# Attention and a two-expert mixture on 8 cores: a slot table instead of scattered rows, five staged chunks and eleven converted ones in groups

## What was changed

- Instead of the scatter, LayerNorm's rows are stored as they are (`xn`). VectorE builds one-hot matrices during attention, 32 matmuls turn them into a table with the token index (`tid`) and the weight (`wslot`) of every slot, and GpSimd gathers each block's rows by it.
- A block's result is scaled by `wslot` at its eviction, now in f32, and an indirect DMA adds it to the rows of the output, into which the projection has put x + attention. The last loop is gone.
- Chunks 0 to 4 are staged: they land in `wnext` a block ahead and VectorE copies each to `wck` for every block (128 x 4096 bf16). Chunks 5 to 15 are converted (22 DMAs) and loaded in groups of 3, 2, 3 and 3. GpSimd's issues are placed by the count of chunks done.
- The projection has four `xin` buffers instead of two, the first four filled during attention.
- In attention s1 comes behind s2 and av, and the q/k matmuls and their evictions are spread over more steps.

```diff
-NALT = 4
-NPAIR = (NCK - NALT) // 2
+NALT = 5
+GROUP = ((5, 3), (8, 2), (10, 3), (13, 3))
+NXI = 4
+NV = 5
...
-    wodd = [at(f"wodd{c}", [128, 4096], BF16, (140 + 8 * c) * K) for c in range(NALT)]
-    wpair = [at(f"wpair{i}", [128, 8192], BF16, (113, 81, 32, 48, 65, 97)[i] * K) for i in range(NPAIR)]
+    wnext = [at(f"wnext{c}", [128, 4096], BF16, (140, 148, 156, 164, 180)[c] * K) for c in range(NALT)]
+    wgrp = [at(f"wgrp{i}", [128, 4096 * n], BF16, (40, 113, 65, 89)[i] * K) for i, (_, n) in enumerate(GROUP)]
...
+        def store_xn(tt):
+            e.dma_start(d_xn[tt * 128:(tt + 1) * 128, :], xntok_r[:, tt, :]).then_inc(sm["xnst"], 16)
...
+        e.wait_ge(sm["s1_mm"], 64 * 6)
+        e.wait_ge(sm["s2_mm"], 128 * 6)
+        for tt in range(NXI):
+            load_xin(tt)
...
+            e.wait_ge(sm["pj_ev"], tt + 1)
+            e.dma_start(d_y[tt * 128:(tt + 1) * 128, :], x1o[tt % 2][:, :]).then_inc(s_x1[tt % 2], 16)
+            if tt + NXI < NT:
+                load_xin(tt + NXI)
...
         for u in range(NU):
-            if s1_step(u) is not None:
-                s1(s1_step(u))
             s2(u)
             for a in av_units(u):
                 av(a)
+            if s1_step(u) is not None:
+                s1(s1_step(u))
...
+                if u == 125:
+                    e.wait_ge(sm["route"], R_TAB)
+                    for i in range(2):
+                        for tt in range(NT):
+                            ins = e.matmul(M[:, 0:NV * NB], lo1h[i][:, tt * 128:(tt + 1) * 128],
+                                           hv[i][:, tt * NV * NB:(tt + 1) * NV * NB],
+                                           start=(i == 0 and tt == 0), stop=(i == 1 and tt == NT - 1))
+                    ins.then_inc(sm["tab_mm"])
...
-            if q < 8 and u % 16 == 8:
-                qk_evict(q, u % 128 // 16, M)
+            if q < 8 and u % 16 in (10, 11):
+                qk_evict(q, u % 128 // 16, M, (u % 16 - 10,))
...
+        for c in range(NALT):
+            e.wait_ge(s_w[c], 32)
+            e.tensor_copy(wnext[c][:, :], wck[c][:, :]).then_inc(sm["dup"])
+        spread_block(1)
         for b in range(NB):
             if b + 1 < NB:
-                spread_block(b + 1)
+                for c in range(NALT):
+                    e.wait_ge(s_wnext[c], 32 * (b + 1))
+                    e.wait_ge(sm["f2_mm"], NCK * b + c + 1)
+                    e.tensor_copy(wck[c][:, :], wnext[c][:, :]).then_inc(sm["cp"])
+                if b >= 1:
+                    spread_block(b + 1)
             e.wait_ge(sm["f2_mm"], NCK * (b + 1))
...
-            e.tensor_copy(yo[b % 4][:, :], pg[2 + b % 2][:, :]).then_inc(sm["y_ev"])
-
-        for tt in range(NT):
-            e.wait_ge(s_yf[tt % 3], 32 * (tt // 3 + 1))
...
+            e.tensor_scalar(yo[b % 2][:, :], pg[2 + b % 2][:, :], wslot[:, b:b + 1], None, ALU.mult
+                            ).then_inc(sm["y_ev"])
...
+        def add_block(b):
+
+            e.wait_ge(sm["y_ev"], b + 1)
...
+            e.indirect_dma_start(d_y, bass.IndirectOffsetOnAxis(ap=tid[:, b:b + 1], axis=0),
+                                 yo[b % 2][:, :], None, compute_op=ALU.add).then_inc(sm["yadd"], 16)
...
+        nexts = {2: (0, 0), 3: (0, 1), 4: (1, 0), 5: (1, 1), 6: (2, 0), 7: (2, 1), 9: (3, 0), 10: (3, 1),
+                 12: (4, 0), 13: (4, 1)}
+        groups = {8: 0, 11: 1, 14: 2, 16: 3}
         for b in range(1, NB):
-            for c in range(NALT):
-                if b + 1 < NB:
-                    e.wait_ge(sm["f2_mm"], NCK * (b - 1) + c + 1)
-                    fetch_cast(b + 1, c)
-            for p in range(NPAIR):
-                e.wait_ge(sm["f2_mm"], NCK * (b - 1) + NALT + 2 * p + 2)
-                fetch_pair(b, p)
+            for done in range(1, NCK + 1):
+                e.wait_ge(sm["f2_mm"], NCK * (b - 1) + done)
+                if done in nexts:
+                    if b + 1 < NB:
+                        c, k = nexts[done]
+                        e.wait_ge(sm["cp"], NALT * (b - 1) + c + 1)
+                        fetch_next(b + 1, c, k)
+                elif done in groups:
+                    fetch_group(b, groups[done])
+                elif done == 1:
+                    if b + 2 < NB:
+                        load_block(b + 2)
+                elif b >= 2:
+                    add_block(b - 2)
+        add_block(NB - 2)
+        add_block(NB - 1)
```

More of the change, by code:

```diff
@@ L26 @@
 NCK = 16
-NALT = 4
-NPAIR = (NCK - NALT) // 2
+NALT = 5
+GROUP = ((5, 3), (8, 2), (10, 3), (13, 3))
+NGROUP = 4
+CONVERT = [(g, k) for g, (_, n) in enumerate(GROUP) for k in range(2 * n)]
+NXI = 4
 NCV0 = 6
@@ L59, in build_program @@
              for k in range(2)] for c in range(NALT)]
-    d_wp = [nc.dram_tensor(f"wp_{i}", [E * 128, 8192], F32, kind="ExternalInput").ap() for i in range(NPAIR)]
+    d_wp = [nc.dram_tensor(f"wp_{i}", [E * 128, 4096 * n], F32, kind="ExternalInput").ap()
+            for i, (_, n) in enumerate(GROUP)]
     d_b2 = nc.dram_tensor("b2", [8, 1024], F32, kind="ExternalInput").ap()
@@ L68, in build_program @@
     d_cf = nc.dram_tensor("cf", [128, 128], F32, kind="ExternalInput").ap()
[L69 to L74, removed]
+    d_cs = nc.dram_tensor("cs", [128, 192], F32, kind="ExternalInput").ap()
+    d_y = nc.dram_tensor("y", [S + 128, DM], F32, kind="ExternalOutput").ap()
+    d_xn = nc.dram_tensor("xn", [S + 128, DM], BF16).ap()
+    d_ws = [nc.dram_tensor(f"ws{i}", [E * 128, 4096 * n], BF16).ap() for i, (_, n) in enumerate(GROUP)]
     sb = nc.alloc_sbuf_tensor
@@ L145, in build_program @@
     rbe = at("rbe", [128, NB * 8], F32, RT + 4736)
+    lo1h = [at(f"lo1h{i}", [128, NT * 128], BF16, (148 + 4 * i) * K) for i in range(2)]
+    hv = [at(f"hv{i}", [128, NT * NV * NB], BF16, 156 * K + i * 6656) for i in range(2)]
+    dg = at("dg", [128, NT * (NB + 1)], BF16, 169 * K)
+    hi1h = at("hi1h", [128, NT * NB], BF16, 169 * K + 1280)
+    hilo = at("hilo", [128, 2 * NT], F32, 171 * K + 512)
+    wpart = at("wpart", [128, 3 * NT], BF16, 171 * K + 640)
+    tab = at("tab", [128, NV * NB], F32, RT)
     projb = at("projb", [1, 1024], F32, 188 * K)
@@ L281, in sync_program @@
         load_wqk(3)
+        for tt in range(NT - NXR, NT):
+            e.wait_ge(sm["xn"], tt + 1)
+            store_xn(tt)
         for q in range(4, 8):
@@ L292, in sync_program @@
         for tt in range(NT):
[L293 to L316, removed]
+            e.wait_ge(sm["pj_ev"], tt + 1)
+            e.dma_start(d_y[tt * 128:(tt + 1) * 128, :], x1o[tt % 2][:, :]).then_inc(s_x1[tt % 2], 16)
+            if tt + NXI < NT:
+                load_xin(tt + NXI)
         for i in range(2):
             e.wait_ge(s_x1[i], 16 * (NT // 2))
-        for tt in range(NT):
[L321 to L332, removed]
+        e.wait_ge(sm["dump"], 16 * 6)
+        e.wait_ge(sm["yadd"], 16 * NB)
     def tensor_program(e):
-        e.wait_ge(sm["pre"], 128)
+        e.wait_ge(sm["pre"], 144)
         def v_group(v):
@@ L797, in route_tokens @@
         yield
-        for back, idx in ((1, nidx), (2, nidx2)):
-            ready()
-            done(e.tensor_tensor(rbe[:, back:NB], be[:, back:NB], be[:, 0:NB - back], ALU.is_equal))
-            yield
-            ready()
-            done(e.tensor_scalar(rbe[:, back:NB], rbe[:, back:NB], float(E * 128), None, ALU.mult))
-            yield
-            if back == 2:
-                ready()
-                done(e.memset(rbe[:, 0:2], 0.0))
-                yield
-            else:
-                ready()
-                done(e.memset(rbe[:, 0:1], 0.0))
-                yield
-            ready()
-            done(e.tensor_tensor(rbe[:, 0:NB], fwidx, rbe[:, 0:NB], ALU.add))
-            yield
-            ready()
-            done(e.tensor_copy(idx[:, :], rbe[:, 0:NB]))
-            yield
+        ready()
+        done(e.tensor_tensor(rbe[:, 1:NB], be[:, 1:NB], be[:, 0:NB - 1], ALU.is_equal))
+        yield
+        ready()
+        done(e.tensor_scalar(rbe[:, 1:NB], rbe[:, 1:NB], float(E * 128), None, ALU.mult))
+        yield
+        ready()
+        done(e.memset(rbe[:, 0:1], 0.0))
+        yield
+        ready()
+        done(e.tensor_tensor(rbe[:, 0:NB], fwidx, rbe[:, 0:NB], ALU.add))
+        yield
+        ready()
+        done(e.tensor_copy(nidx[:, :], rbe[:, 0:NB]))
+        yield
         ready()
@@ L829, in route_tokens @@
         yield
-        for oh, fp, pp in ((oh1, fp1, p1), (oh2, fp2, p2)):
+        for oh, fp in ((oh1, fp1), (oh2, fp2)):
             ready()
@@ L836, in route_tokens, with spread @@
             yield
+        for i, (fp, wt) in enumerate(((fp1, wt1), (fp2, wt2))):
+            ge = dg[:, :].rearrange("p (t b) -> p t b", t=NT)
+            one = hi1h[:, :].rearrange("p (t b) -> p t b", t=NT)
+            low = lo1h[i][:, :].rearrange("p (t j) -> p t j", t=NT)
+            val = hv[i][:, :].rearrange("p (t v b) -> p t v b", t=NT, v=NV)
+            hi, lo = hilo[:, 0:NT], hilo[:, NT:2 * NT]
```

(156 more changed lines are left out.)

177 lines of the change are left out of this document (74 added, 103 removed).

## What the kernel has to compute

```python
xn = layernorm(x)                                  # x: 8 x 2048 x 1024
q, k, v = split(xn @ qkv_w.T + qkv_b)              # 16 heads of 64
att = softmax(q @ k.T / 8) @ v                     # over all 2048 keys
att = att @ proj_w.T + proj_b
logits = xn @ gate_w + gate_b                      # 8 experts
w, idx = top_2(logits); w = softmax(w)
ffn = sum over the 2 chosen experts e of
      w_e * (gelu(xn @ w1[e] + b1[e]) @ w2[e] + b2[e])   # w1: 1024 x 4096, w2: 4096 x 1024
out = x + att + ffn
```

## Where the time went without the edit

| | |
|---|---|
| Time, median of 3 runs | 2719.08 us (2679.54 to 2724.45) |
| Profiled execution, slowest core | 2676.8 us |
| TensorE matmuls (PE) busy | 2146.4 us, 80% |
| VectorE (DVE) busy | 862.8 us, 32% |
| ScalarE (ACT) busy | 1154.1 us, 43% |
| GpSimd (POOL) busy | 686.6 us, 26% |
| Packets of the software DMA queue | 286.08 MB, 62.1% of the engines' span |
| Eviction of a block's result, L980 | 39 times, 1225 ns |
| Loads of pairs, L1067 | 234 issues, 991 ns each |

### One profiled run, no edit

The page is one execution under the profiler, slowest core; times in us unless marked ns, Lnnn a source line. Parts: engine busy times, 40 slices in busy tenths (PEclk is TensorE's granted clock), DMA queues, the critical chain, the costliest instruction groups (busy, mean ns, idle before and its releaser), DMA issues.

```text
span 2676.8 us, 55277 instructions; the slowest of 8 cores (2545.7 to 2676.8 us)
## 1 busy us (share of the span) xinstructions
PE 2146.4 (80%) x20538; PEld 1326.1 (50%) x20538; DVE 862.8 (32%) x985; ACT 1154.1 (43%) x2582; POOL 686.6 (26%) x695
## 2 busy tenths in 40 slices
PE   3888708888888899767989989989898888979960
PEld 2324304444444455423666666656566666656640
DVE  4278607777777698311000000000000000000015
ACT  4557607777777788700222323222232232323320
POOL 1200041001111010002443424434344343434323
PEclk9999858899888898888999989999999999999985
DMA  6999969999999999978493580957638383581029
GB/s 200 138 150 149 138 172 123 112 120 113 119 121 109 111 110 111 153 265 216 90 223 92 101 240 21 174 170 145 203 67 236 95 218 97 100 244 22 13 82 303
DMA packets 143518, 379.27 MB, mean 142 GB/s; under 512 B 61865, under 2 KB 62745, under 8 KB 137122
## 3 DMA queue, kind: packets, MB, share of 16 engines
q0 software_dynamic: 109952, 286.08, 62.1%
q1 hardware_dynamic: 28306, 79.43, 9.6%
q10 hardware_dynamic: 5008, 10.22, 1.3%
HBM read 1080.66 MB, written 146.28 MB: 458 GB/s over the span
## 4 chain that ended last, share of the span: by engine, by line
PE 69%; DMA 15%; issue 8%; ACT 5%; DVE 2%; SPq 0%; POOL 0%; ACTq 0%; DVEq 0%; POOLq 0%
PE pg L560 19%; PE pg L574 18%; PE pg L412 12%; DMA wpair<-ws,nidx 10%; PE pg L390 6%; PE pg L423 5%; PE pg L379 4%; ACT prob L652 2%; PE pg L344 2%; DMA xin<-x 2%; DMA xf<-x 2%; PE pg L523 1%; ACT k L621 1%; ACT q L621 1%; DVE mqparts L890 1%
## 5 line engine op out<-in xcount | busy, mean ns | idle before, releaser
L676 ACT ACTIVATE hb<-pg,b1k 128x128 bf16<-128x128 f32 x1248 | 385.4, 364 | 945.8 <-PE pg L560 754.1
L890 DVE TENSOR_REDUCE mqparts<-pg 128x2 f32<-128x1024 f32 x512 | 613.8, 1221 | 261.5 <-PE pg L392 256.9
L652 ACT ACTIVATE prob<-pg 128x512 bf16<-128x512 f32 x1024 | 581.7, 596 | 184.3 <-PE pg L423 93.1
L560 PE MATMUL pg<-xT,wpair 128*128 128x128 bf16 x7488 | 531.8, 224 | 141.5 <-DMA wpair<-ws,nidx 74.7
L560 PEld LDWEIGHTS pg<-xT,wpair 128*128 128x128 bf16 x7488 | 477.9, 101 | 279.5 <-issue 184.5
L412 PE MATMUL pg<-q,k 128*128 128x512 bf16 (+1 forms) x1024 | 425.7, 416 | 180.8 <-ACT prob L652 175.2
L574 PE MATMUL pg<-wpair,hb 128*128 128x512 bf16 x1872 | 500.9, 390 | 8.8 <-issue 8.2
L1067 POOL DMA_INDIRECT wpair<-ws,nidx x234 | 231.9, 991 | 756.0 <-PE pg L574 602.8
L423 PEld LDWEIGHTS pg<-v_sb,prob 128*128 128x128 bf16 x4096 | 250.8, 104 | 110.1 <-issue 47.0
L423 PE MATMUL pg<-v_sb,prob 128*128 128x65 bf16 x4096 | 284.3, 203 | 0.0
L412 PEld LDWEIGHTS pg<-q,k 128*128 128x128 bf16 (+1 forms) x1024 | 101.9, 100 | 342.6 <-issue 335.3
(11 more groups left out here) (127 smaller groups left out, 1449.8 us busy)
## 6 DMA issues: line engine op xcount, KB each, us to landing
ws<-wp POOLq DMA_DIRECT2D x24, 4096.0 KB, 243.0
xd<-zero ACTq DMA_DIRECT2D x1, 9984.0 KB, 236.4
xl<-xd SPq DMA_DIRECT2D x39, 256.0 KB
ys<-yo SPq DMA_DIRECT2D x39, 256.0 KB
xring<-x SPq DMA_DIRECT2D x16, 512.0 KB, 6.4
stg<-wqk SPq DMA_DIRECT2D x16, 512.0 KB, 18.0
xin<-x SPq DMA_DIRECT2D x16, 512.0 KB, 5.3
x<-x1o SPq DMA_DIRECT2D x16, 512.0 KB, 3.1
```

Source lines behind the costliest of these rows:

```text
L560: ins = e.matmul(f1[s % NF1][:, f * BT:(f + 1) * BT], chunk(b, c)[:, f * 1024 + dt * 128:f * 1024 + (dt + 1) * 128], xT[b % 2][:, dt * 128 ...
L652: e.activation(prob[u % NPR][:, :], half(2, u % 2), AF.Exp, bias=0.0, scale=1.0 / 8.0).then_inc(sm["exp"])
L676: e.activation(hb[s % NHB][:, f * BT:(f + 1) * BT], f1[s % NF1][:, f * BT:(f + 1) * BT], AF.Gelu, bias=b1k[:, 2 * s + f:2 * s + f + 1], sc ...
L890: e.reduce_max(parts[:, :, qt, kn], pg[n % 2][:, :].rearrange("p (h c) -> p h c", h=2), AX.X).then_inc(sm["red"])
```

## Timing with the edit

The edit saved 12.5% of the run time.

The changed kernel takes 2362.76 us (median of 4 runs, 2360.36 to 2470.82) against 2721.76 us for the kernel before (4 runs, 2679.54 to 2808.22): ratio 0.8745, 95% interval 0.8656 to 0.8834. The profiled execution of before, 2676.8 us, is one of its fastest; the traces of the two therefore differ by 318 us and not by 359. The experiments with spaced issues, with bursts, and with fill and conversions moved have no ratio of undisturbed runs; of their runs the least disturbed are quoted.

A forecast was written before the change was run, and what follows sets the result against it. Four stages in a row were taken to set the end: LayerNorm and attention, projection, 39 expert blocks, combine. Gains of 79 + 30 + 84 = 193 us off 2719 gave 2526, predicted as 2530 us, range 2450 to 2610.

The forecast's parts named there:

- The last loop: Combine behind the last matmul: its 87 us disappear, 8 us allowed for scaled eviction and one scatter-add; gain 79 us.
- Projection and first block: Projection and first block's weights: four xin buffers and 6 MB of weights in the way instead of 8 give back 30 us.
- Attention: Attention stage: about 20 us of added VectorE work, perhaps given back by evenly placed evictions; fewer conversions change nothing; zero.
- Expert blocks: 39 expert blocks: excess per change of expert falls from about 27 us to 15 us; 7 x 12 = 84 us back.
- Staged chunks once for each expert: At each new expert: 5 + 11 chunk loads instead of 8 + 12, within the estimated 12 us saved per change.
- The way to the other side: Expert blocks: VectorE's copies delay GpSimd, groups arrive late, 198 us more, ending at 2724; no own chance, within 2% 0.04.

## Review

### Why the prediction was too cautious

The change was forecast to take 193 us off (2530 us, range 2450 to 2610). It took off 359 by the medians, 318 between the two traces, and ended at 2362.76 us, below the range. The direction was right. Of the four terms two were about right and two were wrong, and one stage, LayerNorm, was not considered: it took 14 us longer.

**The main cause.** Of 318 us between the traces of core 0, 95 come from attention, where a 78 us standstill of ScalarE and TensorE went away; 136 from the intervals between the expert blocks' evictions, of which 87 in blocks that load nothing new, where TensorE no longer pauses beside runs of GpSimd's indirect issues, and 49 at the seven new experts; 78 from the last loop; and 24 from the projection and the wait for the first block. LayerNorm's stage took 14 us back.

**The last loop, said 79 us: right.** It was 87 us without a matmul, and what is left behind the start of the last eviction is 11.4 us, where 8 were allowed (with 1.24 us for a plain eviction, which took 1.225).

**Projection and first block, said 30 us: nearly right.** The projection went from 109.4 to 88.8 us and the wait up to the first eviction from 56 to 53 us, together 24.

**Attention, said zero: wrong, and the largest miss.** The forecast set VectorE's added work against better placed evictions, and said that fewer conversions change nothing. TensorE's share in one stretch (85% from 600 to 700 us) was taken for the stage, and the slice with TensorE at 0 for lost records. It was a real wait: ScalarE stood 78 us because the rows that GpSimd scatters were still needed, and the scatter waited 222 us for a zero fill of 9984 KB. The fill in turn landed at 357.7 us, together with the last of six conversions of 4096 KB (360.2 us). With the fill issued ahead of LayerNorm in the kernel before, the wait was 36.5 us and attention 39 us shorter. With the six conversions moved behind the scatter as well the wait was gone on every core, and attention took 843 to 859 us on the four cores of one die, against 834 to 849 in the changed kernel and 932 to 950 before. On the other die it took 912 to 928 us, as ScalarE stood for up to 18.6 us at a time while GpSimd made 27 and 14 indirect issues in a row. The Trainium skill says in "DMA: Bandwidth & Descriptors", section "SWDGE vs HWDGE vs iDMA", that only one queue is allocated for the DMAs that GpSimd issues; the trace agrees, as with six conversions ahead, landed by 344 us, the 32 scatters issued by 312 us kept ScalarE waiting until 378.7 us, and with none ahead there was no wait. The other 16 us of attention (94.7 - 78.4) are the balance of what the prediction did discuss and of a clock that it did not: the changed kernel was faster at a granted clock of 1.00 from 400 to 700 us and slower from 200 to 300 us. The parts were not separated.

**Expert blocks, said 84 us: the amount and the place were wrong.** The time above the pace of full clock was put on the seven new experts alone, at 27 us each, 189 of its 258 us. They held 16.6 us each (intervals of 45.1 against 28.5 us) and fell to 9.7, which gives 49 us. The rest lay in the other 31 intervals, which took 31.6 us instead of 28.5 and fell to 28.8: 87 us. The prediction used only TensorE's wait for weights; right below it the same list has 66 us of pauses without a releaser. They come from a run of indirect DMA issues on GpSimd: with only these spaced, in the kernel before, they were 5 us on a core of the affected die instead of the 53 that eight in a row cost it, and its plain blocks took 28.6 us instead of 31.6; with only these bunched, in the changed kernel, they rose to 147 us on such a core and the kernel took 2575 us. Of the 87 us, some 60 are the pauses themselves; the rest is matmul time, as TensorE was busy for 29.8 us in a plain block at a granted clock of 0.98 and for 28.5 us at 1.00 in the changed kernel. That the pauses bring the lower clock was not tested, and why a run of issues pauses TensorE stays open.

**Staged chunks once for each expert, said to give 12 us at each new expert: 7 were measured, but the mechanism is real.** Loading them twice again cost the changed kernel about 195 us, 27 us for each of seven new experts. That is more than the 49 us that these intervals gained over the kernel before, which loaded its staged chunks twice too. So the price of the second load depends on the order around it; that the new order puts the groups behind the staged loads is a likely reason and was not tested. Which part of the 49 us is bytes and which is placement is not separated.

**The way to the other side.** The strongest rival was that VectorE's copies hold up GpSimd and the groups of weights arrive late, for 198 us more. They do hold it up, but TensorE's waits for the groups did not grow: it waited 46 us for them from 1290 to 2550 us, where it had waited 73 us for the pairs. An issue of a staged load takes 0.99 us alone and up to 2.45 us beside a copy, and the mean rose from 989 to 1161 ns.

```profile
1619.53 1.42 DVE L1073 COPY wck<-wnext 128x4096 bf16<-128x4096 bf16 x1 [0.46 <-PE pg L580]
1621.29 1.23 DVE L1073 COPY wck<-wnext 128x4096 bf16<-128x4096 bf16 x1 [0.34 <-PE pg L580]
```

```profile
1620.25 2.38 POOL L1143 DMA_INDIRECT wnext<-w,nidx  x1 [0.34 <-issue]
1622.93 1.46 POOL L1143 DMA_INDIRECT wnext<-w,nidx  x1 [0.30 <-PE pg L580]
...
1626.45 0.99 POOL L1143 DMA_INDIRECT wnext<-w,nidx  x1 [0.31 <-PE pg L580]
```

The first issue runs beside both copies shown, the second runs beside another copy (1623.04 us), and the last one shown has none beside it. The same section of the Trainium skill says that VectorE in its 2-port mode locks GpSimd out of the memory into which it writes descriptors; these rows agree with it, though none shows the mode. GpSimd had room for it, at 64 of 100 us busy.

### What to carry to other kernels

Whether a zero in the row of busy slices is a wait or lost records is told by the instruction counts and by the other engines: here all 1024 exponentials were there, and ScalarE's timeline shows the wait of 78 us. Pauses that no semaphore explains deserve a histogram over the position in the loop, beside the other engines' issues; indirect DMAs issued in a row by GpSimd cost TensorE up to 152 us on a core here, and spreading them cost a few lines. Bulk traffic in GpSimd's queue delays everything issued behind it, so what another engine needs soon goes ahead of it. Another queue alone was no way out here: the fill was on ScalarE's, and took 236 us beside six conversions and 75 to 79 us ahead of them.

### What the runs showed of the hardware

- Runs of eight indirect DMA issues by GpSimd, 1.3 us apart, pause TensorE by up to 2.5 us at a time on the four cores of one die: 52 to 66 us per core in the kernel before, 49 to 86 in two variants of it on other chips, 125 to 152 us with ten. The cores of the other die had at most 2 us. Which die it is differed between the chips: cores 0 to 3 in the traces of the kernel before and the changed kernel and in that with fill and conversions moved, cores 4 to 7 in that of the early fill and that with bursts. Why these pauses come was not found.
- Runs of 27 and 14 such issues, 1.25 to 1.3 us apart, stopped ScalarE for up to 18.6 us at a time on cores 0 to 3 of one chip, and TensorE with it, but not on cores 4 to 7.
- Six DMAs of 4096 KB issued together by GpSimd landed one after another, the last 284 us after its issue. A fill of 9984 KB on ScalarE's queue landed with them, 236 us after its issue; issued ahead of them it took 75 to 79 us.
- An indirect issue on GpSimd took 0.99 us alone and 1.45 us in the median, up to 2.45, beside VectorE's copy of 128 x 4096 bf16, which itself took 1.27 us in the mean.
- An indirect DMA with accumulation into the output, 128 rows of 4 KB, took GpSimd 1.61 us to issue, and the whole tail from the start of the last eviction was 11.4 us.
